# A four-layer graph network on one core: node stages by per-block statistics, places per unit

## What was changed

The places of the ranking are made integers for each unit in its own 16 columns, and GpSimd waits for each unit's. A row norm takes mean and variance from one `bn_stats` for each block, and scales and shifts 14 blocks on VectorE and 11 on ScalarE. Gain and bias of ln1 to ln3 are applied by ScalarE where it evicts the turned array. Residual sums move into the evictions of the product stages (`into`, a three-dimensional bias, `early`). A batch norm sums 13 of the 25 blocks on TensorE and takes the squares on ScalarE and their sum on TensorE. The slots by source are loaded during `shares0` and cast by GpSimd during `ev`. The stages `keep1` and `res3` go away; the copy is made by ScalarE in the token stage.

```diff
+NORM_CUT = 14
+SUM_CUT = 12
...
+    k.gains = k.sb("gains", [P, 8])
+    for n, s in enumerate(("ln1_g", "ln1_b", "ln2_g", "ln2_b", "ln3_g", "ln3_b")):
+        loads.append((k.gains[:, n:n + 1], a["L1_gnn_" + s].unsqueeze(1)))
...
-                    s, r = n % Q, n // Q
-                    if s == 0:
-                        pool.wait_ge(rowed, r + 1)
+                    s = n % Q
+                    pool.wait_ge(rowed, n + 1)
...
-                        if p == 1 and (not isinstance(i, int) or i):
-                            j = i - 1
-                            dve.wait_ge(ranked, Q * i)
-                            halves = rank[:].rearrange("p u (g t q) -> p (u g) t q", g=2, t=2)
+                        for n, s, _ in group(i, p, lag=2, loops=UL):
+                            dve.wait_ge(ranked, n + 1)
+                            own = slice(16 * s, 16 * s + 16)
+                            halves = rank[:, s, :].rearrange("p (g t q) -> p g t q", g=2, t=2)
                             dve.tensor_tensor(halves[:, :, 1, :], halves[:, :, 1, :], halves[:, :, 0, :], ALU.add).then_inc(conv, 1)
-                            dve.wait_ge(conv, 5 * j + 1)
-                            dve.tensor_copy(rank_i[:, 0], rank[:].rearrange("p u x -> p (u x)")).then_inc(conv, 1)
-                            dve.wait_ge(conv, 5 * j + 2)
-                            dve.tensor_scalar(rank_i[:, 1], rank_i[:, 0], P - 1, None, ALU.bitwise_and).then_inc(conv, 1)
-                            dve.tensor_scalar(rank_i[:, 2], rank_i[:, 0], 7, None, ALU.arith_shift_right).then_inc(conv, 1)
-                            dve.wait_ge(conv, 5 * j + 4)
-                            dve.tensor_scalar(low_f[:], rank_i[:, 1], float(J), None, ALU.mult).then_inc(conv, 1)
-                            dve.wait_ge(conv, 5 * j + 5)
-                            dve.tensor_tensor(k.at[:, ds(j * 16 * Q, 16 * Q)], low_f[:], rank_i[:, 2], ALU.add).then_inc(rowed, 1)
+                            dve.wait_ge(conv, 5 * n + 1)
+                            dve.tensor_copy(rank_i[:, 0, own], rank[:, s, :]).then_inc(conv, 1)
+                            dve.wait_ge(conv, 5 * n + 2)
+                            dve.tensor_scalar(rank_i[:, 1, own], rank_i[:, 0, own], P - 1, None, ALU.bitwise_and).then_inc(conv, 1)
+                            dve.tensor_scalar(rank_i[:, 2, own], rank_i[:, 0, own], 7, None, ALU.arith_shift_right).then_inc(conv, 1)
+                            dve.wait_ge(conv, 5 * n + 4)
+                            dve.tensor_scalar(low_f[:, own], rank_i[:, 1, own], float(J), None, ALU.mult).then_inc(conv, 1)
+                            dve.wait_ge(conv, 5 * n + 5)
+                            dve.tensor_tensor(k.at[:, ds(n * 16, 16)], low_f[:, own], rank_i[:, 2, own], ALU.add).then_inc(rowed, 1)
...
-def slots_stage(k, so):
-
-    slots_in = k.sem("sl_slots_in")
-    with k.block() as block:
-        @block.sync
-        def _(sp):
-            sp.dma_start(so.slot[:], so.ids_dram.rearrange("(e j) w -> e j w", e=P)).then_inc(slots_in, 16)
-
-        @block.vector
-        def _(dve):
-            dve.wait_ge(slots_in, 16)
...
-def product_stage(k, name, terms, out, width, bias, relu=False, across=()):
+def product_stage(k, name, terms, out, width, bias, relu=False, across=(), gain=None, into=None, early=None, behind=None):
...
-                    nc.scalar.copy(xt[0:K, j % 2, :, 0:m * P], pt[0:K, j % 2, :, 0:m * P]).then_inc(turned_in, 1)
+                    if gain is None:
+                        ins = nc.scalar.copy(xt[0:K, j % 2, :, 0:m * P], pt[0:K, j % 2, :, 0:m * P])
+                    else:
+                        ins = act.activation(xt[0:K, j % 2, :, 0:m * P], pt[0:K, j % 2, :, 0:m * P], ACT.Identity, bias=gain[1], scale=gain[0])
+                    ins.then_inc(turned_in, 1)
...
+                if early is not None:
+                    early(Chain(dve, step), dve)
+
+                def add_into(j):
+                    b, m = chunks[j]
+                    if relu:
+                        dve.wait_ge(clipped, j + 1)
+                    else:
+                        dve.wait_ge(written, j + 1)
+                    dve.tensor_tensor(into[:, b:b + m, 0:width], into[:, b:b + m, 0:width], out[:, b:b + m, 0:width], ALU.add)
+
                 for j, (b, m) in enumerate(chunks):
                     dve.wait_ge(made, j + 1)
+                    rows = bias[:, b:b + m, 0:width] if len(bias.shape) == 3 else over_blocks(bias[:, 0:width], [P, m, width])
                     dve.tensor_tensor(out[:, b:b + m, 0:width],
                                       po[:, j % 2, 0:m * stride].rearrange("p (b f) -> p b f", b=m)[:, :, 0:width],
-                                      over_blocks(bias[:, 0:width], [P, m, width]), ALU.add).then_inc(written, 1)
+                                      rows, ALU.add).then_inc(written, 1)
+                    if into is not None and j >= 1:
+                        add_into(j - 1)
+                if into is not None:
+                    add_into(len(chunks) - 1)
+
+            if behind is not None:
+                @block.gpsimd
+                def _(pool):
+                    behind(pool)
...
-    def norm(self, k, out, x, sq, col, gain=None, bias=None, eps=1e-5):
+    def norm(self, k, out, x, gain=None, bias=None, eps=1e-5):
 
         dve, full = self.dve, [P, NB, D]
-        self(dve.tensor_reduce(col[:, 0, :], x[:], AX, ALU.add))
-        self(dve.tensor_scalar(col[:, 0, :], col[:, 0, :], 1.0 / D, None, ALU.mult))
-        self(dve.tensor_tensor(out[:], x[:], wide(col[:, 0, :], D, full), ALU.subtract))
-        self(dve.tensor_tensor(sq[:], out[:], out[:], ALU.mult))
-        self(dve.tensor_reduce(col[:, 1, :], sq[:], AX, ALU.add))
-        self.root(dve.tensor_scalar(col[:, 1, :], col[:, 1, :], 1.0 / D, eps, ALU.mult, ALU.add), col[:, 1, :])
-        self(dve.tensor_tensor(out[:], out[:], wide(col[:, 1, :], D, full), ALU.mult))
+        stats, mean, rstd, apart = k.stats, k.col[:, 0, :], k.col[:, 1, :], k.col[:, 2, :]
+        for b in range(NB):
+            ins = dve.bn_stats(stats[:, b, :], x[:, b, :])
+        self(ins)
+        dve.tensor_tensor(mean, stats[:, :, 1], stats[:, :, 4], ALU.add)
+        dve.tensor_tensor(rstd, stats[:, :, 2], stats[:, :, 5], ALU.add)
+        self(dve.tensor_tensor(apart, stats[:, :, 1], stats[:, :, 4], ALU.subtract))
+        self(dve.scalar_tensor_tensor(apart, apart, 0.25, apart, ALU.mult, ALU.mult))
+        self(dve.scalar_tensor_tensor(rstd, rstd, 1.0 / D, apart, ALU.mult, ALU.add))
+        self.root(dve.tensor_scalar(rstd, rstd, eps, None, ALU.add), rstd)
+        self.normed += 1
+        dve.scalar_tensor_tensor(mean, mean, -0.5, rstd, ALU.mult, ALU.mult).then_inc(self.scaled, 1)
+        dve.wait_ge(self.scaled, self.normed)
+        for b in range(NORM_CUT):
+            ins = dve.tensor_scalar(out[:, b, :], x[:, b, :], k.col[:, 1, b:b + 1], k.col[:, 0, b:b + 1], ALU.mult, ALU.add)
+        self(ins)
+        dve.wait_ge(self.shared, self.normed)
...
-def node_stage(k, name, program, norms=0):
-
-    step, variances, roots = (k.sem(f"{name}_{s}") for s in ("step", "variances", "roots"))
+def node_stage(k, name, program, norms=(), load=None):
+
+    step, variances, roots, scaled, shared = (k.sem(f"{name}_{s}") for s in ("step", "variances", "roots", "scaled", "shared"))
     with k.block() as block:
         @block.scalar
         def _(act):
-            root_program(act, variances, roots, [k.col[:, 1, :] for _ in range(norms)])
+            for n, (out, x) in enumerate(norms):
+                act.wait_ge(variances, n + 1)
+                act.activation(k.col[:, 1, :], k.col[:, 1, :], ACT.Sqrt).then_inc(roots, 1)
+                act.wait_ge(scaled, n + 1)
+                for b in range(NORM_CUT, NB):
+                    ins = act.activation(out[:, b, :], x[:, b, :], ACT.Identity, bias=k.col[:, 0, b:b + 1], scale=k.col[:, 1, b:b + 1])
+                ins.then_inc(shared, 1)
 
         @block.vector
         def _(dve):
-            program(Chain(dve, step, variances, roots), dve)
+            program(Chain(dve, step, variances, roots, scaled, shared), dve)
+
+        if load is not None:
+            @block.sync
+            def _(sp):
+                load(sp)
...
-def global_token_stage(k):
+def global_token_stage(k, kept):
...
+            @block.scalar
+            def _(act):
+                act.wait_ge(step, 1)
+                act.copy(kept[:], k.X[:]).then_inc(copied, 1)
...
+    parts = [(b, min(5, NB - 1 - b)) for b in range(0, NB - 1, 5)]
...
-                for t in range(2):
-                    pe.wait_ge(summed, t + 1)
-                    pe.matmul(pr[:, t, 0:D], k.ones[:], part[:, t, :], start=True, stop=True).then_inc(spread, 1)
+                pe.wait_ge(step, 1)
+                for b in range(SUM_CUT, NB):
+                    pe.matmul(pr[:, 0, 0:D], k.ones[:], x[:, b, :], start=(b == SUM_CUT), stop=False)
```

(158 more changed lines are left out.)

2 lines of the change are left out of this document (removed), and 3 rows, old and new, of the table rows.

## The program it belongs to

```python
def layernorm(x, g, b):                       # rows of 128
    m = x.mean(-1, keepdims=True); v = x.var(-1, keepdims=True)
    return (x - m) * rsqrt(v + 1e-5) * g + b
x = norm(x + L0(x))     # edge softmax, segment sums, then relu(A @ out1 + b) @ out2 + b + x
# L1: global token added to X; then
Xn = layernorm(X, ln1_g, ln1_b)
X = X + relu(((1 + eps) * Xn + segment_sum((Xn @ msg_w + msg_b)[dst], src)) @ lin_w + lin_b)
Xn = layernorm(X, ln2_g, ln2_b)               # attention over edges from Xn @ [Wq, Wk, Wy]
X = X + segment_sum(alpha * ((Xn @ Wy + b)[dst] + (e @ We + b)), src)
Xn = layernorm(X, ln3_g, ln3_b)
x = norm(x + X + relu(Xn @ ffn_w1 + b1) @ ffn_w2 + b2)
# L2: messages relu(relu([x_s, x_d, e] @ W1 + b1) @ W2 + b2), then
x = norm(x + layernorm(x + relu(agg @ Wn + bn), gamma, beta))
# L3: three sage convolutions, a batch norm over the nodes after each of the first two
h = bn1(relu(sage(x))); h = bn2(relu(sage(h)) + h); x = norm(x + layernorm(sage(h), ln_g, ln_b))
```

## The kernel as it stood

| | |
|---|---|
| time, median of 3 | 5841.36 us (5834.29 to 5862.66) |
| profiled execution: its time, its span | 5846.63 us, 5844.8 us |
| mean granted TensorE clock | 0.83 |
| TensorE matmul busy | 3986.0 us (68%) |
| VectorE busy | 3377.1 us (58%), 8132 instructions |
| ScalarE busy | 1570.2 us (27%) |
| GpSimd busy | 3320.6 us (57%) |

### Profiler output for the unedited kernel

How to read it: one execution, slowest core, us unless ns; L and a number is a source line. 1 busy time by engine, 2 the same in 40 slices (tenths; PEclk the granted TensorE clock), 3 DMA queues, 4 the chain that set the end, 5 groups by cost and what they waited for, 6 DMA issues and landing times. The chain is left out here.

```text
span 5844.8 us, 103198 instructions
## 1 busy us (share of the span) xinstructions
PE 3986.0 (68%) x27720; PEld 3325.4 (57%) x27721; DVE 3377.1 (58%) x8132; ACT 1570.2 (27%) x4579; POOL 3320.6 (57%) x3236
## 2 busy tenths in 40 slices
PE   4333333299986666647677777755999999949875
PEld 3222222299973554524666666644888889834333
DVE  7444444388985676476677777765444444441123
ACT  2000000189971467500111111111333333210000
POOL 1777777677767887000677777731777777700000
PEclk9999855599996555578788888867999999979888
DMA  7211111222210356334322222231333333436743
GB/s 229 55 53 54 53 52 53 57 62 52 52 39 17 104 156 176 117 131 150 84 76 76 77 76 77 76 35 31 76 77 77 76 77 77 73 58 232 259 176 137
DMA packets 598217, 536.13 MB, mean 92 GB/s; under 512 B 315789, under 2 KB 531593, under 8 KB 585305
## 3 DMA queue, kind: packets, MB, share of 16 engines
q1 hardware_dynamic: 481497, 370.33, 21.0%
q0 software_dynamic: 116608, 164.52, 11.9%
HBM read 389.08 MB, written 145.44 MB: 91 GB/s over the span
## 5 line engine op out<-in xcount | busy, mean ns | idle before, releaser
L1287 POOL DMA_INDIRECT es_rows<-table_kv,es_far x832 | 816.1, 981 | 726.7 <-ACT es_far L1281 499.6
L277 POOL DMA_INDIRECT ids_by_src<-src_meta,at x782 | 932.4, 1192 | 266.9 <-issue 244.6
L1287 POOL DMA_INDIRECT ms_rows<-table_a,ms_far x832 | 814.4, 979 | 459.2 <-ACT ms_far L1281 239.8
L277 POOL DMA_INDIRECT rows_by_dst<-rk_rows,at x782 | 755.2, 966 | 350.8 <-issue 237.5
L442 PE MATMUL rk_po<-rk_rhs,rk_oht 128*128 128x200 f32 x400 | 203.1, 615 | 616.8 <-DVE rk_m L594 616.8
L886 PE MATMUL ct_slots<-ct_hot 128*128 128x128 bf16 x1408 | 356.3, 280 | 216.6 <-ACT ct_slots L901 91.1
L859 DVE TENSOR_TENSOR ct_hot<-iota_h,seg_key 128x2048 bf16<-128x2048 bf16 x176 | 396.5, 2291 | 173.3 <-PE ct_slots L887 173.3
L442 PEld LDWEIGHTS rk_po<-rk_rhs,rk_oht 128*128 128x128 f32 x400 | 102.5, 317 | 639.7 <-DVE rk_m L594 519.6
L1044 PE MATMUL es_sums<-es_rows,es_woh 128*128 128x193 f32 x1664 | 424.7, 412 | 0.3 <-DVE acc L1038 0.3
L1605 DVE TENSOR_SCALAR ms_oht<-ms_nodes,iota_col 128x512 bf16<-128x512 f32 x208 | 156.1, 751 | 382.9 <-PE ms_nodes L1051 377.0
L610 DVE TENSOR_TENSOR rk_weighed<-rk_rows,att_m 128x512 f32<-128x512 f32 x100 | 69.8, 698 | 517.0 <-DMA rk_rows<-in_edge_attr 517.0
(11 more groups left out here) (462 smaller groups left out, 9967.7 us busy)
## 6 DMA issues: line engine op xcount, KB each, us to landing
sg_gs_rows<-count_src SPq DMA_DIRECT2D x75, 1600.0 KB, 6.3
count_src<-ct_out SPq DMA_DIRECT2D x625, 64.0 KB
gs_rows<-count_dst SPq DMA_DIRECT2D x25, 1600.0 KB, 6.3
count_dst<-ct_out SPq DMA_DIRECT2D x312, 128.0 KB
rows_by_dst<-blank_row SPq DMA_DIRECT2D x1, 28288.0 KB
at_rows<-rows_by_dst SPq DMA_DIRECT2D x208, 136.0 KB
ms_feat<-rows_by_dst SPq DMA_DIRECT2D x208, 128.0 KB
rk_rows<-in_edge_attr SPq DMA_DIRECT2D x390, 64.0 KB
```

The source lines that it names most:

```text
L277: pool.indirect_dma_start(table, bass.IndirectOffsetOnAxis(ap=at[0:lanes, place:place + 1], axis=0), rows[0:lanes], None).then_inc(sent, 16)
L1287: pool.indirect_dma_start(rows[:, s, g, 0:table.shape[1]], None, table, bass.IndirectOffsetOnAxis(ap=far[:, s, g:g + 1], axis=0)).then_inc ...
```

## A guess before measuring

It took GpSimd's scatters to bound the ranking stage and serial VectorE chains the node stages; 9 + 68 + 21 + 23 + 6 + 7 + 8 = 142 us saved gave about 5700 us, 5660 to 5740 in 8 cases of 10.

## On the chip

Faster: a run takes 2.6% less time than it did.

The time after is 5693.69 us (median of 4, 5689.81 to 5698.76) against 5839.57 us before: a ratio of 0.9743, 95% interval 0.9716 to 0.9771. The profiled execution took 5692.22 us.

The account below looks back on a forecast made before the run.

Parts of the forecast that it names:

- residual sums: Node stages: eight VectorE passes of 3.49 us saved, 28 us, less about 5 for tails and early passes not hidden.
- Row norm: Node stages: each norm falls from 18.6 us to 10.5 to 11.5; nine norms give about 68 us.
- The statistics: Inside one row norm: 25 bn_stats of 128 elements at 0.21 us each, 5.3 us.
- The scaling: Inside one row norm: the last step, split between two engines, takes 3 us.
- Gains of ln1 to ln3: Node stages: the gains leave VectorE, six passes of 3.49 us, giving 21 us.
- the scaled B: Node stages: the scaled B gives 2 us.
- The copy of X, its barrier and that of the removed sum: Node stages: the copy of X and the two barriers give 4 us together.
- The slot load: Load issued at 2431.9, casts until 2438.8: it moves under the shares and gives 7 us.
- Batch norms: Each replaces a 5.5 us reduction by matmuls trailing the subtraction; only some 4 us each, 8 for two.
- the matmul: Batch norms: 0.4 us per matmul, from the page's 378 ns for 128x128 f32, with 25 trailing the subtraction.
- The ranking stage: GpSimd's scatters bound it; only their start moves, first scatter from 115.0 to near 105.5, 9 us earlier.
- The rival that the forecast named: A norm's 39 small operations cost half a microsecond each, and TensorE's clock stays lower longer: 5880 us; slower 0.02.

## Looking back

### Why the prediction was right

The main cause of the 146 us is that serial whole-tile passes of VectorE in the node stages were replaced by shorter ones or moved to where VectorE had been waiting. With the nine row norms put back as passes the kernel took 5764.54 us instead of 5693.69, and their stages grew by 66.0 us; with the gains, residual sums, scaled B and the removed sum stage put back (and six broadcast rows loaded again for them) it took 5750.68, and the node and product stages grew by 49.

- Row norm, forecast 68 us for nine: 66 measured, 18.6 us falling to 11.2, within the 10.5 to 11.5 of the forecast. Inside, two estimates were off and partly cancelled. The statistics take 4.93 us (5.3 forecast), because 25 operations of one block follow each other at 0.197 us although each is recorded with 0.276. The scaling takes 4.34 us (3 forecast), since ScalarE needs 0.39 us for each of its 11 blocks where VectorE needs 0.26.
- Gains of ln1 to ln3, 21 forecast; residual sums, 28 less 5 for what is not hidden; the scaled B and the stage res3: together 47 forecast and 49 measured. The 5 us are nearly all one place, the product ffn1, where two early passes of 3.49 us stand in front of the evictions: that stretch takes 23.8 us instead of 19.3 (20.0 with the passes put back).
- The copy of X, its barrier and that of the removed sum, forecast 4: the copy and its stage gave 2.8, the other barrier is in the 49 above. The slot load, forecast 7, gave 7.5 (from the counts' start to `shares0`, 602.8 against 595.3 us). Neither was run alone, but over the eight profiles that stretch is 602.1 to 603.5 us in the four kernels with the slot load in a stage of its own and 593.6 to 595.3 in the four without.
- Batch norms, forecast 8 for two, gave 13.5 (29.8 us each before, 22.2 and 23.9 after), read from the two traces and not run alone. The mis-sized term is the matmul, forecast at 0.4 us a block from another matmul on the page of the profile: it took 0.23 us in the first batch norm, at a granted clock of 1.00, and 0.30 in the second, at 0.77, so the second sum of each ends 7.9 and 9.5 us after the first instead of 14.1.
- The ranking stage, forecast 9 for an earlier start. The first scatter left at 104.5 instead of 115.0, and in this trace attention began 10.3 us earlier. But that size is not sure: with the places alone changed the time fell by 2.6 us only (0.9992, 0.9982 to 1.0002), with places per unit for the first four units only by 7.5 (0.9988, 0.9979 to 0.9997), and with places per unit and every conversion done twice by 13 (0.9983, 0.9973 to 0.9992). The step that the forecast left out is that a scatter does not always take 0.96 us: one that begins just after a VectorE product of two SBUF tiles takes up to 0.5 us more. Over eight profiles, the start of attention less that of the first scatter, less what the scatters took over 0.96 us each, is the same within 0.4 us; that excess was 4.4 before, 4.3 after, and 5.2 to 13.5 in the other six, by how many scatters happened to begin just after such a product. Of the seven kernels with the earlier start the kernel after was profiled at the lucky end. Whether places per unit make such meetings more frequent stays open: there is one trace of the kernel before.
- Missed, put at nothing: the attention stage, whose code is untouched, gained 5.5 us. The change loads six columns of gains and biases instead of six broadcast rows, and the second batch of edge rows is issued behind those loads: the longest wait for scores fell from 37.8 to 31.5 us, and with the rows loaded again beside the columns it was 36.5.

The edge sum's 3.6 us are chance: it took 1097.0 to 1101.7 us in the eight profiles, with no order by kernel. That the forecast sum of 142 us came within 4 us of the 146 is partly luck. The same terms and the missed 5.5 us, read from the traces, add up to some 154 us, the difference of the two profiled executions: the batch norms and the missed attention stage are each 5.5 us above the forecast, the rest within 2 us of it. The 146 are the difference of the medians.

The rival that the forecast named, small operations at half a microsecond each and TensorE's clock at its lower level for longer, did not come: the operations on one block cost 0.20 us (statistics) and 0.26 us (scaling) on VectorE and 0.39 on ScalarE. The clock did fall earlier in the ranking stage (below), at no cost there, and the kernels with the norms or the moved passes put back kept the full clock in it.

### What to carry to other kernels

Where a chain of whole-tile passes on one engine is all that runs, its length is the sum of its passes, and it can be forecast from one row of each kind: the nine norms came out at 66 us for 68, the moved passes at 49 for 47. A pass moved into an engine's waits is free only as far as the waits reach: two passes of 7 us ahead of the first eviction cost 4.5. And look at what the change loads, and what queues behind those loads, even if the stage there is untouched.

### What the runs showed of the hardware

TensorE's granted clock in the ranking stage, start us, length, matmul busy (count), granted clock, DMA share and GB/s, before:

```profile
core 0: us, PE busy (x), PEclk, DMA share, GB/s
115.00:1106.00 991.00, 353.81 (x2834) 0.78 0.19 52
```

and after:

```profile
104.50:1096.00 991.50, 361.28 (x2895) 0.58 0.19 52
```

In the kernel after it fell to its lower level (1.2 GHz) about 0.24 ms into the run, before only near 0.68 ms, with almost the same matmul work. The change does not decide it: with the row norms put back, and the ranking code as in the kernel after, it stayed at 2.4 GHz throughout:

```profile
104.50:1100.00 995.50, 361.35 (x2895) 1.00 0.19 52
```

From the first scatter to the attention stage it took 1004.6 us before, 1004.8 after and 1012.7 in this third kernel, which had the full clock and more long scatters, since GpSimd sets the length of the stage. Nor do the timed runs follow the mean clock: the kernel after took 5692.22 us at 0.802 and 5695.17 at 0.881. Where VectorE waits for TensorE the clock does count. The matmuls of the second sum of the first and of the second batch norm, in the kernel after:

```profile
5282.30:5288.20 5.90, 5.85 (x50) 1.00 0.00 0
5468.50:5476.00 7.50, 7.48 (x50) 0.77 0.00 0
```

A scatter of GpSimd is held up by the weighing, a VectorE operation of 0.69 us with two SBUF inputs, when it begins from about 0.05 to 0.5 us after its start, and then by the rest of that operation less about 0.12 us (0.47 us in the mean for 95 scatters at 0.05 to 0.15 us, 0.25 for 27 at 0.25 to 0.35). A scatter that is already under way is not lengthened (none of 614 that began up to 1 us before a weighing).
